# Gated cross-attention block: low-rank factors loaded as padded rows, and the opening of TensorE reordered

**Profiler page.** How to read it: one execution, slowest core, us unless ns; L and a number is a source line. 1 busy time by engine, 2 the same in 40 slices (tenths; PEclk the granted TensorE clock), 3 DMA queues, 4 the chain that set the end, 5 groups by cost and what they waited for, 6 DMA issues and landing times.

```text
span 301.9 us, 6508 instructions
## 1 busy us (share of the span) xinstructions
PE 296.4 (98%) x2074; PEld 282.9 (94%) x2074; DVE 229.9 (76%) x797; ACT 182.8 (61%) x538; POOL 224.5 (74%) x274
## 2 busy tenths in 40 slices
PE   7999999999999999999999999999999999999995
PEld 5799999999999999999999999999999999999994
DVE  2887787885887787788497788778877887787766
ACT  2775666563775666566465666566666665666661
POOL 3478877785687877777578877787778777877854
PEclk9999999999999999999999999999999999999999
DMA  7864655452786495456265578544445555444013
GB/s 196 330 200 142 246 208 210 143 179 101 250 263 214 154 260 180 172 210 211 84 185 201 210 242 298 191 161 153 170 170 211 210 208 186 160 157 167 35 69 139
DMA packets 16894, 56.39 MB, mean 187 GB/s; under 512 B 2134, under 2 KB 2406, under 8 KB 16861
## 3 DMA queue, kind: packets, MB, share of 16 engines
q1 hardware_dynamic: 16425, 55.19, 53.4%
q10 hardware_dynamic: 436, 0.80, 0.8%
HBM read 35.84 MB, written 16.78 MB: 174 GB/s over the span
## 4 chain that ended last, share of the span: by engine, by line
PE 97%; DVE 1%; issue 0%; POOL 0%; POOLq 0%; ACT 0%; DVEq 0%
PE y_ps L628 67%; PE y_ps L695 10%; PE a_ps L685 10%; PE y_ps L667 2%; PE c_ps L618 2%; PE y_ps L595 1%; PE a_ps L635 1%; PE y_ps L639 1%; PE c_ps L628 1%; PE a_ps L600 1%; PE y_ps L759 0%; PE y_ps L763 0%; PE y_ps L755 0%; PE y_ps L724 0%; PE c_ps L609 0%
## 5 line engine op out<-in xcount | busy, mean ns | idle before, releaser
L628 PE MATMUL y_ps<-wc,xT 128*128 128x256 f32 x1512 | 223.4, 302 | 0.0
L628 PEld LDWEIGHTS y_ps<-wc,xT 128*128 128x128 f32 x1512 | 209.4, 189 | 2.5 <-issue 0.5
L410 POOL TENSOR_TENSOR x_bias<-x,bias_g 128x512 f32<-128x512 f32 x63 | 81.5, 1294 | 57.9 <-DVE x L855 57.8
L396 POOL TENSOR_TENSOR xT<-xt_raw,xT 128x512 fp32r<-128x512 f32 x64 | 83.4, 1303 | 0.1
L503 ACT ACTIVATE expd<-y_ps,neg_max,rs 128x77 f32<-128x77 f32 x63 | 26.3, 418 | 79.5 <-DVE neg_max L841 79.5
L423 POOL TENSOR_TENSOR rs<-stat_eps,half_neg 128x2 f32<-128x2 f32 (+1 forms) x67 | 46.2, 689 | 5.2
L899 DVE SCALAR_TENSOR_TENSOR o_sb<-y_ps,rs,x_bias 128x512 f32<-128x512 f32 x63 | 46.8, 742 | 0.0
L517 ACT ACTIVATE squares<-x,x_nmean 128x512 f32<-128x512 f32 x63 | 44.7, 710 | 1.1 <-DVE x_nmean L863 1.1
L695 PEld LDWEIGHTS y_ps<-stacks,pT 110*128 110x128 f32 x254 | 39.2, 190 | 5.5
L830 DVE BATCH_NORM_STATS2 bn<-x_sb 128x6 f32<-128x512 f32 x64 | 43.8, 684 | 0.0
L855 DVE SCALAR_TENSOR_TENSOR x<-a_ps,x_sb 128x512 f32<-128x512 f32 x63 | 42.7, 678 | 0.8 <-PE a_ps L685 0.8
(11 more groups left out here) (94 smaller groups left out, 193.3 us busy)
## 6 DMA issues: line engine op xcount, KB each, us to landing
x_sb<-in_x SPq DMA_DIRECT2D x32, 512.0 KB, 4.4
xt_raw<-in_xt SPq DMA_DIRECT2D x31, 512.0 KB, 5.2
out<-o_sb SPq DMA_DIRECT2D x31, 512.0 KB, 3.0
stacks<-v_hi SPq DMA_DIRECT2D x2, 308.0 KB
w_all<-in_w SPq DMA_DIRECT2D x2, 256.0 KB, 6.6
stacks<-v_hi SPq DMA_DIRECT2D x2, 252.0 KB
stacks<-v_lo SPq DMA_DIRECT2D x2, 252.0 KB
stacks<-v_hi SPq DMA_DIRECT2D x2, 192.0 KB
```

The costliest lines, as they stand in the source:

```text
L396: pool.tensor_tensor(xT[:, k % TRING, 1, :, :], xt_raw[:, k % XRING // UNIT, k % UNIT, :, :], xT[:, k % TRING, 0, :, :].bitcast(F32), ALU. ...
L410: pool.tensor_tensor(x1_bias[:, q, :], x1[:, j, :], bias_g[:, :], ALU.add).then_inc(x1b_ready, 1)
L628: mm = pe.matmul(y_half(k, h)[:, 0:n], xT[:, k % TRING, part, c, :], wc[:, c, w, h * H:h * H + n], start=(c == 0 and part == 0 and w == 0) ...
```

**Timings so far.**

| what | value |
|---|---|
| time, median of 3 runs | 303.79 us (303.32 to 303.99) |
| span of the profiled execution | 301.9 us |
| TensorE (PE) busy | 296.4 us, 98% |
| VectorE, ScalarE, GpSimd busy | 229.9, 182.8, 224.5 us |
| granted TensorE clock, 0 to 30 us | 1.00 in every stretch read |
| waits of PE in the first 40 us | 1.6 us for the identity, 0.2 us for up_st |
| weight load of the up factor (L763) | stood 1.56 us before it, put down to the DMA of low_out_sb |
| DMA moved, 2 to 5 us / 6 to 11 us | 144 to 244 GB/s / 363 to 414 GB/s |

**Computes.**

```
x: (4, 2048, 512)   ctx: (4, 77, 512)   W: (512, 512)   lora_down: (4, 100)  lora_up: (50, 4)
down_aux: (100, 512)   up_aux: (512, 50)

def xattn(h, c):
    p = softmax(einsum('bsd,bvd->bsv', h, c))
    return einsum('bsv,bvd->bsd', p, c)

def ffn(h):
    low = up_aux @ (lora_up @ (lora_down @ down_aux))
    return einsum('bsi,oi->bso', h, W) + b + einsum('bsi,oi->bso', h, low)

x = x + tanh(g_xattn) * xattn(layernorm(x), ctx)
x = x + tanh(g_ffn)   * ffn(layernorm(x))
```

**Patch.** The down factor is padded from 100 to 112 rows and carries the two gates as two more columns. The up factor is padded from 50 to 64 rows. W loses its two gate columns. The first context is read as 80 rows instead of 77. Up factor and context swap places in ScalarE's queue, and the last W block and the first x tile swap queues. TensorE runs six fillers instead of eight, multiplies the up factor first, then the down factor, then spreads the gates over all partitions with a one-row product, and turns W blocks 0, 1 and 2 ahead of the low-rank products.

```diff
-    LR = low_in.shape[1] - D
+    LR = low_out.shape[1] - D
+    G = LR + D
...
+    V_UP = -(-V // BY) * BY
...
         def load_w(eng, c):
-            at, end = 2 + c * D if c else 0, 2 + (c + 1) * D
-            eng.dma_start(w_all[:, at:end], W[:, at:end]).then_inc(ld_w[c], 16)
+            eng.dma_start(w_all[:, c * D:(c + 1) * D], W[:, c * D:(c + 1) * D]).then_inc(ld_w[c], 16)
...
             sp.dma_start(low_in_sb[:, :], low_in).then_inc(ld_in, 16)
             load_w(sp, 0)
             load_w(sp, 2)
-            load_w(sp, 3)
+            sp.dma_start(xt_raw[:, 0, 0, :, :].rearrange("p c r -> p (c r)"), xt_in[0, :, 0:D]).then_inc(ld_first_xt, 16)
...
         def _(act):
-            act.dma_start(c_rows[1:VP, :], ctx_in[0]).then_inc(ld_ctx, 16)
             act.dma_start(low_out_sb[:, :], low_out).then_inc(ld_out, 16)
+            act.dma_start(c_rows[1:1 + V_UP, :], ctx_in.rearrange("b v d -> (b v) d")[0:V_UP, :]).then_inc(ld_ctx, 16)
             load_w(act, 1)
-            act.dma_start(xt_raw[:, 0, 0, :, :].rearrange("p c r -> p (c r)"), xt_in[0, :, 0:D]).then_inc(ld_first_xt, 16)
+            load_w(act, 3)
...
             act.wait_ge(low_mm, 1)
+            act.activation(up_st[:, :], up_bank(), ACT.Copy).then_inc(up_hi_ok, 1)
+            act.wait_ge(low_mm, 2)
             act.activation(dn_st[:, :], a_ps[0:LR, :], ACT.Copy).then_inc(dn_hi_ok, 1)
-            act.wait_ge(low_mm, 2)
-            act.activation(up_st[:, :], up_bank(), ACT.Copy).then_inc(up_hi_ok, 1)
...
-            act.wait_ge(ld_w[0], 16)
-            act.activation(tg[:, :], w_all[:, 0:2], ACT.Tanh).then_inc(tg_ok, 1)
+            act.wait_ge(gates_mm, 1)
+            act.activation(tg[:, :], gates_ps(), ACT.Tanh).then_inc(tg_ok, 1)
...
             pe.wait_ge(ident_ok, 4)
-            stay_busy(8)
+            stay_busy(6)
+            pe.wait_ge(ld_out, 16)
+            pe.matmul(up_bank(), low_out_sb[:, 0:LR], low_out_sb[:, LR:LR + D], start=True, stop=True)\
+                .then_inc(low_mm, 1)
             pe.wait_ge(ld_in, 16)
             pe.matmul(a_ps[0:LR, :], low_in_sb[:, 0:LR], low_in_sb[:, LR:LR + D], start=True, stop=True)\
                 .then_inc(low_mm, 1)
+            pe.wait_ge(first_row_ok, 2)
+            pe.matmul(gates_ps(), first_row[:, :], low_in_sb[:, G:G + 2], start=True, stop=True).then_inc(gates_mm, 1)
...
-            pe.wait_ge(ld_out, 16)
-            pe.matmul(up_bank(), low_out_sb[:, 0:LR], low_out_sb[:, LR:LR + D], start=True, stop=True)\
-                .then_inc(low_mm, 1)
+            w_transposes(0)
             prep(0, TURN)
-            w_transposes(0)
+            w_transposes(1)
             w_transposes(2)
+            pe.wait_ge(up_ok, 1)
             pe.wait_ge(dn_ok, 1)
-            pe.wait_ge(up_ok, 1)
             low_rank(0)
-            w_transposes(1)
             low_rank(1)
             low_rank(2)
             w_transposes(3)
...
+    def padded(a):
+
+        rows = -(-a.shape[0] // 16) * 16
+        return np.concatenate([a, np.zeros((rows - a.shape[0], a.shape[1]), a.dtype)])
...
+        "low_in": padded(np.concatenate([down, gates], axis=1)),
+        "low_out": padded(np.concatenate([thrice(L0_ffn_lora_up), np.transpose(L0_ffn_up_aux)], axis=1)),
```

More of the change, by code:

```diff
@@ L60, in build_kernel @@
         xT = sb("xT", [P, TRING, 2, KC, P], F32R)
-        low_in_sb = sb("low_in_sb", [low_in.shape[0], LR + D])
+        low_in_sb = sb("low_in_sb", [low_in.shape[0], LR + D + 2])
+        first_row = sb("first_row", [low_in.shape[0], P])
         low_out_sb = sb("low_out_sb", [U, LR + D])
@@ L66, in build_kernel @@
         ct = sb("ct", [P, 2, 2, KC, P], F32R)
-        w_all = sb("w_all", [P, 2 + KC * D])
+        w_all = sb("w_all", [P, KC * D])
         up_st = sb("up_st", [LR, D], F32R)
@@ L100, in build_kernel @@
         xt_raw = sb("xt_raw", [P, XRING // UNIT, UNIT, KC, P])
-        w_part = w_all[:, 2:2 + KC * D].rearrange("p (c o i) -> p c o i", c=KC, o=KC)
+        w_part = w_all[:, :].rearrange("p (c o i) -> p c o i", c=KC, o=KC)
         y_ps = ps("y_ps", [P, YRING, 2, D])
@@ L155, in up_bank, with gates_ps @@
             return y_ps[0:LR, 0, 0, :]
+        def gates_ps():
+            return y_ps[:, 0, 1, H:H + 2]
         def w_bank(c):
@@ L165, in build_kernel @@
         zeroed, ident_ok, tg_ok, biasg_ok = (sem(n) for n in ("zeroed", "ident_ok", "tg_ok", "biasg_ok"))
+        first_row_ok, gates_mm = (sem(n) for n in ("first_row_ok", "gates_mm"))
         low_mm, dn_hi_ok, dn_ok, up_hi_ok, up_ok = (
@@ L780, in _ @@
         def _(dve):
+            dve.memset(first_row[:, :], 0.0).then_inc(first_row_ok, 1)
+            dve.wait_ge(first_row_ok, 1)
+            dve.memset(first_row[0:1, :], 1.0).then_inc(first_row_ok, 1)
             dve.memset(expd[:, :, :], 0.0).then_inc(expd_ok, 1)
@@ L963, in _ @@
             prep(0, CENTRE)
+            dve.wait_ge(up_hi_ok, 1)
+            dve.tensor_tensor(up_st[LQ:2 * LQ, :], up_bank()[LQ:2 * LQ, :], up_st[LQ:2 * LQ, :].bitcast(F32),
+                              ALU.subtract).then_inc(up_ok, 1)
             dve.wait_ge(dn_hi_ok, 1)
@@ L967, in _ @@
                 .then_inc(dn_ok, 1)
-            dve.wait_ge(up_hi_ok, 1)
-            dve.tensor_tensor(up_st[LQ:2 * LQ, :], up_bank()[LQ:2 * LQ, :], up_st[LQ:2 * LQ, :].bitcast(F32),
-                              ALU.subtract).then_inc(up_ok, 1)
             prep(0, TURN)
@@ L1004 @@
     xt = np.reshape(np.transpose(xt, (0, 4, 2, 3, 1)), (b * n // (UNIT * 128), 128, UNIT * d))
-    gates = np.broadcast_to(np.concatenate([g_xattn, g_ffn]), (128, 2))
+    gates = np.broadcast_to(np.concatenate([g_xattn, g_ffn]), (L0_ffn_down_aux.shape[0], 2))
     rows = np.reshape(L0_ffn_W, (d // 128, 128, d // 128, 128))
     rows = np.reshape(np.transpose(rows, (1, 2, 0, 3)), (128, d * d // 128))
+    down = np.concatenate([thrice(np.transpose(L0_ffn_lora_down)), L0_ffn_down_aux], axis=1)
     ins = {
-        "x": x, "xt": xt, "ctx": ctx_1024, "w": np.concatenate([gates, rows], axis=1),
+        "x": x, "xt": xt, "ctx": ctx_1024, "w": rows,
         "b": L0_ffn_b,
-        "low_in": np.concatenate([thrice(np.transpose(L0_ffn_lora_down)), L0_ffn_down_aux], axis=1),
-        "low_out": np.concatenate([thrice(L0_ffn_lora_up), np.transpose(L0_ffn_up_aux)], axis=1),
+        "low_in": padded(np.concatenate([down, gates], axis=1)),
+        "low_out": padded(np.concatenate([thrice(L0_ffn_lora_up), np.transpose(L0_ffn_up_aux)], axis=1)),
     }
```

**Forecast.** TensorE was taken to bound the kernel (97% of the chain). Its savings, about 0.4 us of slow work and a 0.20 us wait, were capped by ScalarE's 0.4 to 0.5: 303.79 - 0.45, about 303.3 us, range 302.7 to 303.9.

**Outcome.** Change in run time: +0.96%.

The changed kernel takes 306.71 us (median of 6, 305.65 to 307.63); the kernel before took 303.55 us beside it. The ratio is 1.0096, with a 95% interval of 1.0073 to 1.0118: slower by about 2.9 us by the ratio, while the two medians lie 3.16 us apart. The profiled execution spans 304.9 us, before 301.9.

The account below looks back on a forecast made before the run.

Parts of the forecast that it names:

- speed up at the same moment as before: TensorE's opening: full rate comes when it did before, so 0.74 us less slow work is worth about 0.4 us.
- a late up factor: Opening: TensorE stands still behind six fillers, both factor products run at the slow 1.93 us; time ends near 304.3 us.
- W and the context no later: Opening loads: W and x no later in bytes ahead of them; no time was set for a later context.
- start near 4.4 us: TensorE's opening: with four filler instructions (0.95 us) gone, the up product could start then instead of a product at 5.16.
- The tie with VectorE's last low block: First scores: the fourth wants the block near 14.4 us, made at 13.62 to 14.34, so ScalarE's start limits TensorE's gain.
- ScalarE's start on W: Opening: ScalarE's scaling of W, at 10.09 us before, moves 0.4 to 0.5 us earlier, after context columns and tanh.

**Why the prediction was wrong.**

The forecast was 303.3 us, in a range of 302.7 to 303.9, from a gain of 0.45 us; measured were 306.71 us against 303.55.

**The main cause is the slow start of TensorE.** The forecast took it that TensorE would speed up at the same moment as before, so that 0.74 us of slow work saved was worth 0.4 us. That step failed. In the profile of the changed kernel the two factor products take 1.97 us each, where the second took 1.07 us before, and the slow rate lasts to about 12.6 instead of 7.0 us. The first tile's probabilities are turned at 20.20 instead of 18.07 us, 2.13 us of the 3.0 us by which the spans differ. With eight fillers put back the profiled execution is fast at 6.99 us and that delay is 0.64 us, so by these two profiles 1.49 us of it are the slow rate. The medians show less: 305.78 us with the eight fillers against 306.71, with intervals that overlap. That fewer fillers do harm by themselves is shown in the kernel before: with six fillers as the only change it took 304.97 us (ratio 1.0032, 1.0004 to 1.0060), with four of ten executions above 305.9 us, where three of 67 executions of the unaltered kernel lie there. That these four had a late full rate is inferred from their times, as none of them was profiled. The fillers looked like spare time; with two fewer, long executions became frequent. Two more fillers behind a stop of 0.48 us for the up factor did not help (308.45 us), so their number alone is not what counts.

The forecast priced both factor products at the slow rate only for a late up factor, at 0.86 us, and took the slow rate to end with them. The factor's weight load waited 0.27 us, both products ran slow, and so did the transposes of W behind them.

By the lengths of its products, the slow rate is the lower of TensorE's two levels, 1.2 of 2.4 GHz; the record of the granted clock does not show it there, it reads 1.00. With eight fillers and 32 unused bytes behind W, the granted clock was recorded as 0.50 between 12 and 14 us, after a 1.66 us stop for a block of W, and the four transposes of a block took 1.12 us as it set in; the changed kernel's first four take 1.09 us, and 0.60 us at the full rate. The Trainium skill, "TensorE: Matmul & The Clock Gate", Part 1, says that "the default state is throttled, and activity releases the throttle". The trace agrees so far that equal products are slow first and fast later (1.97 against 1.07 us). It does not show that the changed kernel's TensorE did less: it is recorded busy in every microsecond from 2 to 12 us and was slow until about 12.6. So why cutting two fillers delays the full rate stays open.

**W and the context no later.** The forecast took W and x to be no later, by the bytes ahead of them, and gave the context no term. That failed in part. In its queue block 1 of W had 305 KB ahead of it instead of 267, and in the profiles it landed near 8.8 us instead of 8.0, block 3 near 10.7 instead of 9.1; block 0 came sooner, near 5.4 instead of 6.3, and the first x tile at about the same time. VectorE gets the context at 6.79 instead of 4.93 us. In the changed kernel's own profile TensorE waits for none of these, slow as it is. With eight fillers it stops 0.42 us for block 1 at 9.37 us, the block whose turning had been put ahead. With the new queue places alone in the kernel before, the context came at 6.62 us and the median was 305.04 us, with five of ten executions at a mean clock of 0.992 or 0.993; its interval, 0.9995 to 1.0058, just reaches no change. Behind stops of 1.66 and 0.71 us, in two runs, TensorE had a granted clock of 0.50 for more than 3 us; behind one of 0.42 us it kept its rate.

**What the forecast did not have: the addresses.** The forecast had no term for the loop. W without its gate columns moved the buffers behind it against multiples of 64 bytes, and the six context products of each tile became 2 to 5 ns longer: 0.015 us per tile, 0.94 us in all. From the first tile to the last but one lie 274.35 to 275.10 us in the four profiles with the change's buffer places, 273.51 to 273.72 in the three with 32 unused bytes behind W, and 273.38 to 273.41 in the three with the places of the kernel before. So the 32 bytes take back most of the loss; with eight fillers the kernel then took 305.04 us, against 305.78 with the fillers alone. Moving pT (the turned probabilities) by 32 bytes in the kernel before, and what lies behind it by 64, cost 0.51 us in the loop and gave 304.12 us.

**What held.** TensorE is the path to the end (98% of the chain). The up product did start near 4.4 us (4.49), so the feared late factor was not the way in which the time was lost. The tie with VectorE's last low block is there: TensorE's weight load waits 0.22 us for it at 16.52 us. But ScalarE's start on W, which was to come 0.4 to 0.5 us earlier than 10.09 us, came at 12.23 us.

**What stays open.** With fillers, buffer places, the turning of block 1 and the last W block all put back, and the up factor, padding and gates product kept, the kernel took 304.50 us (ratio 1.0021, 0.9990 to 1.0051); what is left is not clear of zero, and the steps between are no wider than their intervals. Which executions get their full rate early is not explained, and over the profiles it follows neither the number of fillers nor the stops: with six fillers and a stop of 0.47 us TensorE was fast at 6.82 us, with six and a stop of 0.27 us slow to about 12.6, with eight and no wait recorded slow until about 13.6. The padded rows were never run apart from the up factor's first place in its queue, so what each did for the load is not known. Which buffer besides pT makes the other half of the loss in the loop was not tried. With a gates product 128 columns wide instead of 2 the changed kernel took 305.91 us, with an interval that overlaps its own without that edit.

**What to carry to other kernels.**

Filler products ahead of the first data can decide how often TensorE reaches its full rate early: before shortening them, compare the lengths of equal products early and late in the trace, and judge by some ten executions, as one profile can be of the early kind by luck. Moving one load forward moves another back, so look who waits for that one, and count with a stop of TensorE the slow stretch that can follow it. After a change of buffers, compare the period of the steady loop: 0.015 us per tile is a third of this result, and no line of the loop was edited.

**What the runs showed that was not expected.**

The full rate comes at different moments to the same opening: the kernel before was slow until about 7.0 us in its profile, and with only pT moved its factor products were both fast, from 5.13 us on. The Trainium skill, "TensorE: Matmul & The Clock Gate", Part 1, says that the moment varies from run to run, by half a microsecond either way. The spread here is wider, about 1.9 us between these two profiles, and the measurement decides. In time, the kernel before with six fillers took 303.48 to 306.58 us over ten executions. The granted clock reads 1.00 in the first 10 us of each profile where it was read, though the first products there take nearly twice their later time; only a fall after a first rise was recorded (0.50). And pT read as weights is slower at 0 than at 32 bytes past a multiple of 64 in these layouts: 0.51 us over 62 tiles, in one profile each.
